# Two PSUM banks for the attention's fills and three for its plain scores

### What does this kernel compute?

```python
qkv = x @ qkv_w.T + qkv_b
qkv = qkv.reshape(b, n, 3, N_HEADS, HEAD_DIM)
qkv = jnp.transpose(qkv, (2, 0, 3, 1, 4))
q, k, v = (qkv[0], qkv[1], qkv[2])
attn = jnp.einsum('bhqd,bhkd->bhqk', q, k) * SCALE
attn = jax.nn.softmax(attn, axis=-1)
out = jnp.einsum('bhqk,bhkd->bhqd', attn, v)
out = jnp.transpose(out, (0, 2, 1, 3)).reshape(b, n, dim)
return out @ out_w.T + out_b
```

### What does the change do?

`FILLS` becomes 2, so the fills rotate over banks 5 and 6, and each waits for the reader of the fill two places ahead of it in the order, where it was three. Bank 7 goes to the plain scores: tile s of batch b uses bank 2, 3 or 7 by (16b + s) mod 3, and waits for the maximum of three tiles before, where it was two.

```diff
-        FILLS = 3
+        FILLS = 2
+
+        def score_bank(b, s):
+            return (2, 3, 7)[(16 * b + s) % 3]
...
-                if n == 0 and not (isinstance(b, int) and 16 * b + s < 2):
-                    pe.wait_ge(Att.mx, 16 * b + s - 1)
+                if n == 0 and 16 * b + s >= 3:
+                    pe.wait_ge(Att.mx, 16 * b + s - 2)
                 j = 2 * jp + n
-                done = mm(ps[:, 2 + s % 2, n * SEQ:(n + 1) * SEQ], qst[heads(hh), u, j, c * P:(c + 1) * P],
+                done = mm(ps[:, score_bank(b, s), n * SEQ:(n + 1) * SEQ], qst[heads(hh), u, j, c * P:(c + 1) * P],
                           kst[heads(hh), u, j, :], True, True)
...
-                dve.tensor_reduce(mx[:, c, j:j + 2], ps[:, 2 + s % 2, :].rearrange("p (n k) -> p n k", n=2),
+                dve.tensor_reduce(mx[:, c, j:j + 2], ps[:, score_bank(b, s), :].rearrange("p (n k) -> p n k", n=2),
```

### Where does the old version spend its time?

One profiled execution on the slowest core, in us unless ns is written; L12 is line 12 of the kernel. 1 busy time (PEld: TensorE's weight loads), 2 busy tenths in 40 slices (PEclk: granted clock), 3 DMA queues, 4 the chain that ended last, 5 costly groups with the idle time before them and its releaser, 6 DMA issues.

```text
span 854.0 us, 22244 instructions
## 1 busy us (share of the span) xinstructions
PE 695.8 (81%) x7583; PEld 486.2 (57%) x7583; DVE 576.9 (68%) x1269; ACT 515.5 (60%) x1268; POOL 480.7 (56%) x501
## 2 busy tenths in 40 slices
PE   0663697898999957978898989988869798888888
PEld 0432686788888822333343434433238687877778
DVE  6699893766777376746986888975344256776646
ACT  3864874666666424746785878866453466766632
POOL 4995604677772478555177572166664336767640
PEclk9998599899999965887997999997568899999999
DMA  6222301232334142122122222121112212222217
GB/s 195 75 74 43 100 1 29 59 84 80 83 81 65 39 129 63 46 76 62 57 67 75 73 58 63 58 70 44 50 43 80 63 46 71 84 76 76 72 45 263
DMA packets 75810, 62.35 MB, mean 73 GB/s; under 512 B 11059, under 2 KB 68059, under 8 KB 75720
## 3 DMA queue, kind: packets, MB, share of 16 engines
q1 hardware_dynamic: 66632, 43.10, 17.6%
q0 software_dynamic: 9088, 17.98, 7.8%
HBM read 35.14 MB, written 26.68 MB: 72 GB/s over the span
## 4 chain that ended last, share of the span: by engine, by line
PE 52%; DVE 16%; ACT 10%; issue 8%; another core or an unknown queue 4%; DMA 3%; POOL 3%; SPq 1%; ACTq 0%; DVEq 0%; POOLq 0%
PE ps L995 25%; PE ps L1139 7%; PE ps L1382 7%; DVE mx L2431 5%; PE ps L1154 5%; ACT h L1591 3%; PE ps L1395 3%; DMA gy<-rows 2%; PE ps L1179 2%; POOL gy L840 2%; ACT xn L1504 1%; DVE xres L1903 1%; DVE stats L1813 1%; PE ps L1358 1%
## 5 line engine op out<-in xcount | busy, mean ns | idle before, releaser
L2431 DVE TENSOR_REDUCE mx<-ps 128x2 f32<-128x512 f32 x256 | 169.8, 684 | 62.5 <-PE ps L995 52.7
L1591 ACT ACTIVATE h<-ps,b1T 128x256 f32<-128x256 f32 x440 | 171.7, 478 | 59.3 <-PE ps L995 43.1
L1718 ACT ACTIVATE scratch<-ps 128x512 f32<-128x512 f32 x256 | 147.9, 599 | 71.4 <-PE ps L995 58.6
L995 PE MATMUL ps<-qkst 32*128 32x256 f16 x1024 | 112.6, 298 | 34.2 <-DVE mx L2431 23.6
L995 PE MATMUL ps<-xg,w1s 128*128 128x256 f16 x936 | 117.4, 276 | 23.4 <-issue 18.7
L799 POOL DMA_INDIRECT scratch<-rows,tok_i x78 | 90.3, 1157 | 70.6 <-DVE tok_i L2216 35.3
L942 POOL DMA_INDIRECT ytok<-yst,didx x78 | 92.1, 1181 | 58.1 <-DVE yst L2246 37.1
L1139 PE MATMUL ps<-w2s,hhi 128*128 x1248 | 118.6, 220 | 2.8 <-issue 1.7
L995 PEld LDWEIGHTS ps<-xg,w1s 128*128 x936 | 87.7, 99 | 38.3 <-issue 27.7
L1617 ACT ACTIVATE xg<-ps 128x512 f16<-128x512 f16 x78 | 46.5, 597 | 94.9 <-PE ps L1179 63.2
L2186 DVE SCALAR_TENSOR_TENSOR hlo<-h,hhi 128x1024 f16<-128x1024 f32 x78 | 95.6, 1225 | 2.7
(11 more groups left out here) (303 smaller groups left out, 1152.5 us busy)
## 6 DMA issues: line engine op xcount, KB each, us to landing
qkst<-qk SPq DMA_DIRECT2D x32, 256.0 KB
gy<-rows SPq DMA_DIRECT2D x39, 136.0 KB
ysorted<-yst SPq DMA_DIRECT2D x39, 128.0 KB
h<-in_L_ffn_ew SPq DMA_DIRECT2D x16, 256.0 KB, 3.1
qk<-hhi SPq DMA_DIRECT2D x32, 128.0 KB
xres<-in_L_attn_a_x SPq DMA_DIRECT2D x4, 512.0 KB, 6.1
rows<-hl SPq DMA_DIRECT2D x4, 512.0 KB, 3.1
qk<-hhi SPq DMA_DIRECT2D x32, 64.0 KB
```

What stands on the lines that cost most here:

```text
L995: return pe.matmul(o, a, b, start=start, stop=stop)
L1591: last = act.activation(h32[:, u % 2, f], HB[u % 2][:, f], ACT.Gelu_apprx_tanh, bias=b1T[:, ds(e * CH + c, 1)], scale=1.0 / PS)
L1718: act.activation(prb[:, (s // 4 * 4 + (s + 2) % 4) % 8, :], ps[:, s % 2, :], ACT.Exp, scale=HD ** -0.5 / (PS * PS))\
L2431: dve.tensor_reduce(mx[:, c, j:j + 2], ps[:, 2 + s % 2, :].rearrange("p (n k) -> p n k", n=2), AX_X, ALU.max).then_inc(Att.mx, 1)
```

### How fast was the old version?

| | before |
|---|---|
| median of 3 runs | 855.74 us (854.48 to 856.68) |
| profiled execution, span | 854.0 us |
| TensorE matmuls, busy | 695.8 us (81%) |
| VectorE, busy | 576.9 us (68%) |
| ScalarE, busy | 515.5 us (60%) |
| GpSimd, busy | 480.7 us (56%) |
| row maxima of plain scores, VectorE | 256 x 684 ns = 169.8 us busy in the rows |

### Did it help?

New time over old: 0.9962, so close to no change.

| | before | after |
|---|---|---|
| median of 20 runs each | 857.23 us (850.09 to 860.05) | 853.93 us (849.51 to 859.08) |
| ratio to before | | 0.9962, 95% interval 0.9946 to 0.9978 |
| profiled execution, span | 854.0 us | 852.0 us |

The kernel became faster by 3.3 us, somewhat over half of what was forecast.

A forecast was written before the change was run, and what follows sets the result against it. The prediction took the handover of plain scores between a nearly full TensorE and a VectorE not far behind as the limit. From 855.7 us it took 7.5 for the third score bank and added 1.5 for the fills: 849.7, predicted 850, range 838 to 858.

The forecast's parts named there:

- main term: Batches with scores and transposed scores side by side: a third score bank saves 0.5 us in each of about 15, 7.5 us.
- Both engines are nearly full in the steady stretch: Where plain scores are handed over: TensorE busy 27.35 of 30 and 27.55 of 30 us, VectorE 25.91 and 26.20.
- slack to use: In the 120 us stretch VectorE idled 16.8 us for scores, so both sides were said to have slack.
- The score waits would shrink: Weight loads waited 17.5 us for maxima in 120 us; a third bank lets TensorE run on during VectorE's other work.
- the chain's 2.5 us a batch: The chain runs through the maxima for 14.4% of 120 us, 17.3 us; a fifth to a quarter was taken as gain.
- The fills with two banks would cost 1.5 us: Fills in the attention: TensorE, getting earlier, waits at the second turn-back, say 0.1 us a batch, 1.5 us in all.
- The one place that was called tight: Batch at 436 us: second turn-back at 444.71 follows the low half, ending at 444.66, tight by 0.05 us.
- The way to a slower kernel: Score waits only move to the fills, which lose 0.3 us a batch: about 860 us; slower by over 0.3%, chance 0.16.

### Why the prediction failed in its main term: the waits went, the time mostly stayed

**The main cause.** In the attention's steady stretch TensorE is held by the time that VectorE takes over its row maxima, not by the number of score banks. With the change the six batches that ran at the full granted clock took 96.4 us, as before, and VectorE was busy 56.8 of 65.3 us in four of them, as before (56.6 of 65.2). When the maxima were shortened from 683 to 420 ns in the changed kernel, the whole kernel took 851.76 us against 866.54 us for the kernel before on that chip, a ratio of 0.9831, where the change by itself had 0.9962 and, measured again, 0.9922; and the same six batches took 90.7 us. A third score bank gives TensorE no more than one more step of lead. It has to wait again at the next operand from VectorE, whose queue runs at its own pace: in one batch 0.59 us of waiting between two scores became 0.67 us of waiting for the last maximum, just ahead of the turned maxima. Between 400 and 520 us the matmuls lost 8.0 us to waits for other engines before and 8.9 us after.

How far it is VectorE's total work in a batch, and how far its delay at the few places where TensorE needs an operand, is not separated. Both shrink when the maxima do. The order of the work has some part: with the work unchanged, but two row statistics moved away from the last maximum, the six batches took 95.1 us.

**Where the 3.3 us came from.** In the two traces, from the start of the first maximum to that of the last exponential, the attention is 3.4 us shorter (311.8 and 308.4 us). The two profiled executions differ by only 2.0 us as a whole, so this is close to the 3.3 us between the medians partly by chance. Of the 3.4 us, 1.4 us lies at the start, where only plain scores run and TensorE has the lower granted clock (0.50): 15.07 us became 13.63 us. It was 15.1 us in both kernels with two score banks and 13.6 to 13.7 us in all with three and maxima of full length, so this part is the third bank's. There a score takes TensorE 0.60 us, and the maxima came every 0.60 us with three banks, where with two every second one in a row was some 0.19 us late for want of its score; the sixteenth started 0.85 us sooner. The six full-clock batches gave nothing. The other ten gave the remaining 2.0 us. Batch 13 alone took 2.2 us less, and it ran at a mean clock of 0.91 before and 1.00 after, so that part cannot be told from what the clock does there.

**Point by point.**

- Both engines are nearly full in the steady stretch: right. But from VectorE's 16.8 us of idle time in 120 the prediction concluded that there was slack to use. That idle time is short pieces of waiting for TensorE's scores, between operands that each engine needs of the other, and most of it remained (13.1 us). In batches 4 and 5 VectorE was busy 28.3 of 31.2 us before.
- The score waits would shrink: right, from 17.5 to 4.4 us in 120 us.
- A fifth of the chain's 2.5 us a batch, 0.5 us in each of 15 batches, 7.5 us, would turn into time: this is the step that failed. It took a wait that goes for time that is gained, and for the fifth it gave no row. In the six full-clock batches the gain was 0.0 us in one trace of the changed kernel and 0.3 us in another, at most 0.1 us a batch, with the cost of the fills in it. The chain's share of the maxima did not fall either: it went from 14.4% to 17.4% in the 120 us and from 14.7% to 14.4% over the whole attention.
- The fills with two banks would cost 1.5 us, 0.1 us a batch: with that part alone the kernel stood at 1.0002 of before (0.9974 to 1.0029), so the cost is not told from zero, and 1.5 us is inside the interval. In the five batches at full clock in both traces it was 0.1 us a batch, as said. The one place that was called tight, the second turn-back behind the low half of queries and keys, did become a wait (2.1 us of weight loads in 120 us, of which 0.7 us of matmul time).
- The way to a slower kernel, waits that only move: that they move is what happened in the steady batches, though mostly to the turned maxima and to the scores that wait for exponentials; the extra loss of 0.3 us a batch did not come.
- The range of 838 to 858 us held 853.93 us, and the direction was right. That the direction held is in part luck: the one gain that surely belongs to the third bank lies at the start, where plain scores run alone, and the prediction counted nothing there. The forecast of 850 us from 855.7 was a gain of 0.7%, and 0.4% was measured.

The Trainium skill, Perfetto Trace Analysis (Optimizing Tensor Performance, Matmuls), has independent matmul groups rotate through different PSUM banks so that one is emptied while the next is computed. The trace agrees on the waits, 17.5 to 4.4 us, and the time did not follow them in the steady batches. The Trainium skill, VectorE: DVE Perf Modes (Rules for kernel authors), calls `tensor_reduce` the slowest operation of VectorE and says to consider restructuring where it is on the hot path. Here the maxima are 10.9 of about 16 us of a batch (16 x 0.683 us), and it was their length that moved the time. That the operation is slower than others this trace does not show: a subtraction over the same 512 elements, the low half of queries and keys, took 0.68 us too.

**What stays open.** The second measurement of the changed kernel, 0.9922, is lower than the first, and their intervals barely overlap. Its runs had a mean granted clock of 0.909, and those of the kernel before beside it 0.900. Within the runs of one kernel a clock higher by 0.01 went with 1.8 us less (20 runs of the changed kernel, first measurement), 2.2 us less (12 runs of the kernel before beside the second) and 5.2 us less (12 runs with the fills' two banks alone). By these slopes the clock would make 2 to 5 us of the 6.4 us, an estimate. Whether the change itself raises the clock was not tried.

### What carries over to other kernels?

A deeper rotation of buffers turned waits into time only where TensorE had nothing but scores to hand to VectorE and both worked at nearly the same pace, as at the start of this attention. Where the program makes TensorE wait for the same engine at another place soon after, as in the steady batches (28.3 of 31.2 us busy), the wait moved there. So before counting a wait as gain, list the places where one engine needs an operand of the other, since the lead that a buffer gives ends at the first of them, and ask what that wait will be. A high busy share of the emptying engine does not decide it by itself: it was 91% in batches 4 and 5, where the third bank brought nothing, and 96% at the start, where it paid.

### What was not expected of the hardware?

The kernel before took a median of 866.5 us on one chip and 856 to 857 us in two measurements elsewhere, which is more than the change brings. The mean granted clock of the runs was 0.895 there against 0.900 in one of the others, which by the slopes above explains only a part. Within 20 runs of the changed kernel the clock and the time were loosely tied (correlation -0.38), in 12 runs with the fills' two banks alone more closely (-0.75).

A maximum over twice the elements in PSUM took 683 ns against 420 ns, 263 ns for 256 more elements in each partition, or 1.03 ns each. If the time grows in a straight line, about 157 ns of every one are fixed, an estimate from these two lengths. In a row without waits the maxima of 683 ns started 0.60 us apart, so the records of two neighbours overlap by some 80 ns, and their pace is faster than their length says.
